# Output projection for four batches at a time, and the threshold search started within the previous tile's extraction

**Profile.** How to read it: one execution, slowest core, us unless ns; L and a number is a source line. 1 busy time by engine, 2 the same in 40 slices (tenths; PEclk the granted TensorE clock), 3 DMA queues, 4 the chain that set the end, 5 groups by cost and what they waited for, 6 DMA issues and landing times. The chain is left out here.

```text
span 4753.0 us, 64430 instructions
## 1 busy us (share of the span) xinstructions
PE 4372.9 (92%) x19386; PEld 2359.9 (50%) x19386; DVE 2836.4 (60%) x6599; ACT 1947.6 (41%) x4308; POOL 493.0 (10%) x412
## 2 busy tenths in 40 slices
PE   7999999999999999999999488888599999999998
PEld 4544445444455445444545244444355555555555
DVE  6446447445464464474454478888556666666665
ACT  2333333323333333333233466666245555555554
POOL 1001001001010010010010112121220000000000
PEclk9999999999999999999999699999799999999999
DMA  3000000000000000000000200000321111111110
GB/s 123 17 20 11 27 13 9 27 20 17 17 14 17 20 11 27 11 10 27 20 10 6 99 23 32 27 33 24 109 68 33 33 33 33 33 33 33 33 33 9
DMA packets 73137, 141.85 MB, mean 30 GB/s; under 512 B 7449, under 2 KB 10749, under 8 KB 71764
## 3 DMA queue, kind: packets, MB, share of 16 engines
q1 hardware_dynamic: 72916, 139.19, 9.5%
HBM read 119.51 MB, written 19.66 MB: 29 GB/s over the span
## 5 line engine op out<-in xcount | busy, mean ns | idle before, releaser
L329 ACT ACTIVATE a_p<-a_p,a_low 100x361 f32<-100x361 f32 x512 | 302.0, 590 | 574.6 <-DVE a_low L491 574.2
L660 PE MATMUL a_av<-a_wo,a_qo 128*100 128x512 f32 x1024 | 446.7, 594 | 2.4 <-DVE a_qo L474 1.3
L588 PE MATMUL a_pj<-a_xT,a_wq 128*128 128x400 f32 x1024 | 371.5, 508 | 20.8 <-DVE a_qo L466 20.0
L633 PE MATMUL a_sc<-a_kn,a_qo 128*100 128x361 f32 x1024 | 366.2, 481 | 22.1 <-DVE a_low L491 22.1
L887 ACT ACTIVATE b_sgn<-b_w_raw,b_nt 128x2048 bf16<-128x2048 f32 x150 | 300.0, 2000 | 183.0 <-DVE b_nt L1002 136.4
L606 PE MATMUL a_pj<-a_wk,a_cT 128*121 128x512 f32 x768 | 353.8, 604 | 18.3 <-ACT a_cT L260 11.4
L1201 PE MATMUL b_o<-b_w_out,b_hT 128*128 128x512 f32 x800 | 352.3, 598 | 18.9 <-DVE b_y L1071 18.9
L1924 PE MATMUL c_pj<-c_wvT,c_cT 128*121 128x512 f32 x768 | 352.2, 594 | 0.0
L284 ACT COPY a_pT<-a_tb 121x300 f32<-121x300 f32 x256 | 101.8, 398 | 603.6 <-PE a_tb L641 603.6
L622 PE MATMUL a_pj<-a_wv,a_cT 128*121 128x512 f32 x768 | 346.2, 594 | 0.0
L1921 PE MATMUL c_pj<-c_cT,c_wkT 128*128 128x361 f32 x1024 | 343.4, 473 | 0.0
(11 more groups left out here) (240 smaller groups left out, 6998.9 us busy)
## 6 DMA issues: line engine op xcount, KB each, us to landing
a_c_in<-in_ctx_dram SPq DMA_DIRECT2D x32, 484.0 KB
c_c_in<-in_ctx_dram SPq DMA_DIRECT2D x32, 484.0 KB
c_f_in<-in_L_ffn_factors_dram SPq DMA_DIRECT2D x8, 1024.0 KB, 5.6
a_c_in<-in_ctx_dram SPq DMA_DIRECT2D x32, 238.0 KB
c_c_in<-in_ctx_dram SPq DMA_DIRECT2D x32, 238.0 KB
a_x_in<-in_x_dram SPq DMA_DIRECT2D x8, 800.0 KB
a_x_res<-in_x_dram SPq DMA_DIRECT2D x32, 200.0 KB
x<-a_x_res SPq DMA_DIRECT2D x32, 200.0 KB
```

The costliest lines, as they stand in the source:

```text
L329: nc.scalar.activation(p[:, r, 0:E], p[:, r, 0:E], ACT.Exp, bias=low[:, r:r + 1], scale=-1.0, accum_out=tot[:, r:r + 1]).then_inc(exp_set, 1)
L588: last = nc.tensor.matmul(pj_bank(part, u)[:, 0:GT], wq[:, c, h * HD:(h + 1) * HD], xT[:, c, :], start=c == 0, stop=c == DC - 1)
L633: nc.tensor.matmul(sc[r % 2][0:S, 0:E], qo[:, h, j * S:(j + 1) * S], kn[:, j % 2, i, :], start=True, stop=True).then_inc(s_full, 1)
L660: last = nc.tensor.matmul(av[0:S, :], qo[:, h, j * S:(j + 1) * S], wo[:, h, :], start=h == 0, stop=h == NH - 1)
```

**Timings so far.**

| what | before |
|---|---|
| time, median of 3 runs | 4763.23 us (4762.74 to 4763.54) |
| profiled execution, its own time | 4755.19 us |
| its span | 4753.0 us |
| PE busy | 4372.9 us, 92% |
| DVE busy | 2836.4 us, 60% |
| ACT busy | 1947.6 us, 41% |
| stage 1, about 0 to 2625 us | PE busy 558.16 of 600 us from 1200 to 1800, DVE 323.30, ACT 191.75 |
| stage 2, tiles from about 2740 to 3380 us | PE busy 108.35 of 120 us from 3100 to 3220, DVE 97.70, ACT 77.62 |
| stage 3, from about 3460 us | PE busy 999.33 of 1000 us from 3600 to 4600 |

**Computes.**

```python
def _L0_xattn_ref(...):
    q = _rmsnorm((x @ Wq + bq) by heads, qn_w)      # 16 heads
    k = _rmsnorm((ctx @ Wk + bk) by heads, kn_w)    # 4 heads, each for 4 query heads
    v = (ctx @ Wv + bv) by heads
    probs = softmax(q @ k.T * scale + mask)
    return (probs @ v, heads side by side: 100 x 2048) @ Wo

def _L0_ffn_ref(x, W_syn, b_syn, W_out, b_out, gamma, beta):
    z = x_flat @ ternary_quant(W_syn).T + b_syn
    k = max(1, int(N * (1.0 - TARGET_SPARSITY)))    # 204 of 2048
    topv, _ = jax.lax.top_k(z, k)
    thresh = topv[:, -1:]
    hidden = jnp.where(z >= thresh, jax.nn.relu(z), 0.0)
    out = hidden @ ternary_quant(W_out).T + b_out
    return layernorm(x + out, gamma, beta)

x = x + _L0_xattn_ref(_layernorm(x), ctx, ...)
x = x + _L0_ffn_ref(_layernorm(x), ...)
```

**Patch.** In the first stage the output projection is computed transposed, for four batches together: for each of the four blocks of 128 output columns ("oT"), 16 matmuls with the weights as the stationary operand and 400 columns moving; the block is evicted, transposed back for each batch ("o") and added to the residual, which is now loaded and stored for four batches at once. All this stands at the group's end; two of the next group's query projections are placed around the last transposition. The evicted block shares its buffer with the normalised input.

In the second stage the first three thresholds of tile t+1 are set within `extract` of tile t, so two counts and the verifying pass follow them on ScalarE; the order on VectorE changes with it. The verification accepts a row where two values equal the threshold. The last threshold step is reduced by one count, and is zero where the count is off by at most one. The residue of the diff (buffers, semaphores, numbering of the banks) is left out here.

```diff
@@ -96,8 +96,6 @@
                 todo.append(("PV", *before))
             if ahead:
                 todo += fill_b[i]
-            if i == 0 and j:
-                todo.append(("out", j - 1))
             if i == 0 and ahead:
                 todo.append(("K", n, 0))
             todo += [("T", j, i, 0), ("T", j, i, 1)]
@@ -105,9 +103,9 @@
     if part == 1:
         todo += queries[0]
     todo.append(("PV", GB - 1, KV - 1))
-    if part == 1:
-        todo += queries[1]
-    return todo + [("out", GB - 1)]
+    queries_first, queries_next = (queries[1][:1], queries[1][1:]) if part == 1 else ([], [])
+    todo += [("oT", 0), ("oT", 1), ("o", 0), ("oT", 2), ("o", 1), ("oT", 3), ("o", 2)]
+    return todo + queries_first + [("o", 3)] + queries_next
 
 
 def phase_a(nc, x, ctx, mask, Wq, bq, Wk, bk, Wv, bv, Wo, qn_w, kn_w, x1):
@@ -125,7 +123,9 @@
         msk = sb("mask", [S, E])
         ident, ones = sb("ident", [P, P]), sb("ones", [P, P])
 
-        x_in, xn = sb("x_in", [S, GB, D]), sb("xn", [S, GB, D])
+        x_in, xn_oT = sb("x_in", [S, GB, D]), sb("xn_oT", [P, GB * D])
+        xn = xn_oT[0:S, :].rearrange("p (j d) -> p j d", j=GB)
+        oT = xn_oT[:, 0:DC * GT].rearrange("p (c s) -> p c s", c=DC)
         stats, mv, rstd = sb("stats", [S, GB, 6]), sb("mv", [S, GB, 2]), sb("rstd", [S, GB])
         xT = sb("xT", [P, DC, GT])
...
@@ -188,8 +189,8 @@
                 sp.dma_start(c_in[:, k, 0:2, :], ctx[bass.ds(b, 1), 0:2 * EW, :].rearrange("o (c p) d -> p (o c) d", p=EW)).then_inc(c_ld[k], 16)
                 sp.dma_start(c_in[0:rows, k, 2, :], ctx[bass.ds(b, 1), 2 * EW:E, :].rearrange("o p d -> (o p) d")).then_inc(c_ld[k], 16)
 
-            def load_residual(b, k):
-                sp.dma_start(x_res[:, k, :], x[bass.ds(b, 1), :, :].rearrange("o s d -> (o s) d")).then_inc(r_ld[k], 16)
+            def load_residual(g):
+                sp.dma_start(x_res[:], x[bass.ds(g * GB, GB)].rearrange("b s d -> s b d")).then_inc(r_ld, 16)
 
             sp.wait_ge(pad_set, 2)
...
@@ -217,11 +217,11 @@
                     if j == 1 and part == 1:
                         sp.wait_ge(xn_set, g * GB + GB)
                         sp.dma_start(x_in[:], x[bass.ds(g * GB + GB, GB)].rearrange("b s d -> s b d")).then_inc(x_ld, 16)
-                    sp.wait_ge(av_free, avn.at(part, g, ("out", j)) + 2)
-                    sp.dma_start(x1[bass.ds(b, 1), :, :].rearrange("o s d -> (o s) d"), x_res[:, k, :]).then_inc(r_st[k], 16)
-                    sp.wait_ge(r_st[k], (g * 2 + j // 2 + 1) * 16)
-                    if part == 1 or j < GB - 2:
-                        load_residual(b + 2, k)
+                sp.wait_ge(res_set, (g + 1) * DC)
+                sp.dma_start(x1[bass.ds(g * GB, GB)].rearrange("b s d -> s b d"), x_res[:]).then_inc(r_st, 16)
+                sp.wait_ge(r_st, (g + 1) * 16)
+                if part == 1:
+                    load_residual(g + 1)
 
             def ctx_used(part, g, j):
 
@@ -474,12 +474,21 @@
                     nc.vector.tensor_copy(qo[:, i * HPK:(i + 1) * HPK, j * S:(j + 1) * S],
                                           av[:, 0:HPK * S].rearrange("p (h s) -> p h s", h=HPK)).then_inc(av_free, 1)
 
-                def evict_out(j):
-
-                    dve.wait_ge(av_full, avn.at(part, g, ("out", j)) + 1)
-                    dve.wait_ge(r_ld[j % 2], (g * 2 + j // 2 + 1) * 16)
-                    nc.vector.tensor_tensor(x_res[:, j % 2, :], av[0:S, :], x_res[:, j % 2, :],
-                                            ALU.add).then_inc(av_free, 1)
+                def evict_out(c):
+                    key = ("oT", c)
+                    dve.wait_ge(pj_full, pjn.at(part, g, key) + 1)
+                    nc.vector.tensor_copy(oT[:, c, :], pj_bank(part, key)[:, 0:GT]).then_inc(pj_free, 1)
+
+                def add_out(c):
+
+                    b = c % 2
+                    if c == 0:
+                        dve.wait_ge(r_ld, (g + 1) * 16)
+                    dve.wait_ge(t_full[b], tn[b].at(part, g, ("o", c)) + 1)
+                    at = x_res[:, :, c * P:(c + 1) * P]
+                    nc.vector.tensor_tensor(at, tb[b][0:S, :].rearrange("p (j d) -> p j d", j=GB), at, ALU.add).then_inc(t_free[b], 1)
+                    dve.wait_ge(t_free[b], tn[b].at(part, g, ("o", c)) + 1)
+                    dve.sem_inc(res_set, 1)
 
                 for j in range(GB):
...
@@ -534,8 +543,6 @@
                             else:
                                 evict_keys(part, g, j + 1, 3)
                         normalise(i, 1)
-                        if i == 0 and j:
-                            evict_out(j - 1)
                         if i == 0 and ahead:
                             evict_key(part, g, j + 1, 0, n)
                         evict_probs(part, g, j, i, 1)
@@ -547,7 +554,11 @@
                 if part == 1:
                     evict_x(1, g)
                 evict_pv(GB - 1, KV - 1)
-                evict_out(GB - 1)
+                evict_out(0)
+                for c in range(1, DC):
+                    evict_out(c)
+                    add_out(c - 1)
+                add_out(DC - 1)
 
             passes(dve, body)
...
@@ -651,15 +662,25 @@
                         last = nc.tensor.matmul(av[:, 0:HPK * S], v[:, j % 2, e, i * HD:(i + 1) * HD],
                                                 pT[:, e, :, :], start=e == 0, stop=e == EN - 1)
                     last.then_inc(av_full, 1)
-                elif kind == "out":
-                    _, j = u
-                    if part == 1 and j == 0:
+                elif kind == "oT":
+                    _, c = u
+                    if part == 1 and c == 0:
                         pe.wait_ge(o_in, 16 * O_LOADS)
-                    pe.wait_ge(av_free, avn.at(part, g, u) + 1)
+                    pe.wait_ge(pj_free, pjn.at(part, g, u) + 1)
                     for h in range(NH):
-                        last = nc.tensor.matmul(av[0:S, :], qo[:, h, j * S:(j + 1) * S], wo[:, h, :], start=h == 0,
+                        if c == 0 and h == NH - HPK:
+                            pe.wait_ge(av_free, avn.at(part, g, ("PV", GB - 1, KV - 1)) + 2)
+                        last = nc.tensor.matmul(pj_bank(part, u)[:, 0:GT], wo[:, h, c * P:(c + 1) * P], qo[:, h, :], start=h == 0,
                                                 stop=h == NH - 1)
-                    last.then_inc(av_full, 1)
+                    last.then_inc(pj_full, 1)
+                elif kind == "o":
+                    _, c = u
+                    b = c % 2
+                    pe.wait_ge(pj_free, pjn.at(part, g, ("oT", c)) + 3)
+                    pe.wait_ge(t_free[b], tn[b].at(part, g, u))
+                    for j in range(GB):
+                        last = nc.tensor.transpose(tb[b][0:S, j * P:(j + 1) * P], oT[:, c, j * S:(j + 1) * S], ident[:])
+                    last.then_inc(t_full[b], 1)
 
             for u in orders[0]:
...
@@ -902,12 +924,12 @@
 
             def tile(t, k, prev, prev2, more_z, more_ln):
                 evaluate(t, k, 0)
+                evaluate(t, k, 1)
                 if prev:
                     verify(t - 1, 1 - k)
-                evaluate(t, k, 1)
+                evaluate(t, k, 2)
                 if more_ln:
                     ln_root(t + 2)
-                evaluate(t, k, 2)
                 if prev:
                     evict_hidden(t - 1, 0)
...
@@ -1001,35 +1023,45 @@
                 nc.vector.tensor_scalar(step_w[:], zsd[:], -1.0 / (N * DENSITY), None, ALU.mult).then_inc(u_a, 1)
                 nc.vector.scalar_tensor_tensor(nt[:], zsd[:], -QUANTILE, zmv[:, 0:1], ALU.mult, ALU.subtract).then_inc(t_set, 1)
 
-            U_STEPS = EVALS
+            U_STEPS = EVALS + 2
 
             def next_try(t, e):
 
                 link = linked(dve, u_a, t * U_STEPS + (1 + e))
                 dve.wait_ge(e_set, t * EVALS + (e + 1))
                 link(nc.vector.tensor_scalar(off[:], esum[:], 0.5 * DAMP[e], (N / 2 - AIM) * DAMP[e], ALU.mult, ALU.add))
+                if e == EVALS - 2:
+                    link(nc.vector.tensor_scalar(near[:], off[:], -DAMP[e], DAMP[e], ALU.max, ALU.min))
+                    link(nc.vector.scalar_tensor_tensor(off[:], off[:], 1.0, near[:], ALU.mult, ALU.subtract))
                 nc.vector.scalar_tensor_tensor(nt[:], off[:], step_w[:], nt[:], ALU.mult, ALU.add).then_inc(t_set, 1)
 
-            def extract(t, k):
+            def extract(t, k, more_z):
 
                 link = linked(dve, thr_a, t * 4)
                 dve.wait_ge(e_set, t * EVALS + EVALS)
                 link(nc.vector.tensor_scalar(cut[:], nt[:], -1.0, None, ALU.mult))
+                link(nc.vector.tensor_scalar(idx[:], esum[:], -0.5, TOPK - N / 2, ALU.mult, ALU.add), wait=False)
+                if more_z:
+                    first_try(t + 1)
                 link(nc.vector.scalar_tensor_tensor(below[:], z[k], cut[:], z[k], ALU.is_lt, ALU.mult), wait=False)
```

(50 more changed lines are left out.)

**Estimate beforehand.** It took TensorE, which never waits long, to bound the first stage and VectorE's order to set the second stage's tile. The first stage's -64 us and the second's 25 us won gave -89 us, about 4674 us, range 4640 to 4715.

**Outcome.** New time over old: 1.0135, so slower.

The kernel after took 4827.2 us (4820.48 to 4827.9, four runs) beside 4762.98 us (4761.89 to 4763.54): the ratio is 1.0135, 95% interval 1.012 to 1.015, 64 us slower. The profiled execution has a span of 4817.9 us, 64.9 more than before.

What follows compares the result with a forecast made beforehand.

Steps and rivals of the forecast that it cites:

- the strongest way to the other side: Second stage: one row outside the window of eight sends one tile into the fallback, giving 4789 us; slower had chance 0.04.
- The reason given for the branch: Second stage's threshold search: the changed last step leaves one row outside the window of eight, so the fallback runs.
- The size of the branch: Second stage's fallback: 25 rounds of two passes over 2048 columns at 2.3 us each, about 115 us for one tile.
- The projection: First stage's output projection on TensorE: 43.0 us a group in place of 55.3, 98 us less over 8 groups.
- Transposes and the exposed wait: First stage, given back: 128 transposes, 21 us, and TensorE's wait for the evicted context in 24 more batches, 24 us.
- The last store's 3 us: End of the first stage: the last store is four times as large and costs about 3 us.
- The queries' start: First stage, group's end: VectorE's eviction before the second query projection wins some 2 us back 7 times, 14 us.
- The first stage as a whole: Sum of the first stage's terms: -98 + 21 + 24 - 14 + 3 = -64 us.
- The second stage: VectorE's new order cuts TensorE's 39.3 us wait for the normalised input in 22 tiles; 25 us taken as won.

**Why the prediction was wrong.**

It forecast 4674 us and named as the strongest way to the other side that one row misses the search and one tile goes into the branch, 4789 us. That way came, and the time was 4827.2 us. The gains that it summed are mostly there; its chance of 4% for a slower kernel and its reason for the branch were wrong. That 4789 lies near the measured time is in part luck: the 38 us between them are 17 for a branch that was priced too low and some 21 for gains that were put too high.

**The main cause: the first stage's new output projection rounds otherwise, one row of the seventh tile then fails the search for its threshold, and the branch that repairs it costs 132 us.** With the projection computed for four batches and nothing else changed, the kernel took 4844.5 us and ran the branch, 90 us more than the kernel before on the same chip; with the same projection and every first threshold shifted by 0.000001 of a row's deviation it took 4715.1 us and didn't, 48 us less than the kernel before on its chip. With everything changed, 4692.6 us were measured once the last step moved each threshold by 0.01 of a count more, against 4822.7 us with the old last step, on the same chip. The rounding itself wasn't measured; it is what is left, since the projection alone brings the branch and leaves the search untouched.

How the row fails is argued, and the two small shifts bear it out. The search aims at a count of 199.5, which a count of whole values never meets, except where the threshold equals a value: the sign of zero is zero, the count is half, and at 199.5 the distance to the aim is zero, up to rounding. The threshold stays, the last count is half too, no rank from 1 to 8 equals it, and the row is verified as bad, by the old test and by the new one. A search worked out in float32 from the reference's own hidden values finds such a row in that tile: row 861 of 3200, counted from 0, counts 199.5 at its third and fourth threshold, and leaves it only by its last digit. With the hidden values summed in double precision the same row counts 199 there and never a half. The chip's own counts weren't read out, so which row it is there stays open, as does how many rows of other inputs would do the same.

**The reason given for the branch was wrong.** The prediction put it down to the reduced last step leaving a row outside the window of eight, the largest values below the threshold among which the 204th is picked. The old last step put back left the branch in (4822.7 us), and the new last step alone in the old kernel brought none (4784.2 us). The step that failed is that the projection was taken for a pure change of order and shape: it was priced by its columns, and that its sums may round otherwise was not thought of, though a branch on exact counts stood behind it. The sum of the forecast has nothing for it, and it took 132 us.

**The size of the branch was too low.** 25 rounds of two passes at 2.3 us were called 115 us. TensorE stood for 132.3: the 25 rounds run from 2849.12 to 2975.61 us in the trace, 126.5 us or 5.06 each, with gaps between the passes. The copy ahead, a last maximum and the second masking of the hidden values come on top, less what TensorE still did at the start.

**The projection: right.** 98 us were forecast for 400 columns in place of 512, and its busy time fell by 98.4 us (446.7 to 348.3).

**Transposes and the exposed wait: right.** 21 us of transposes were forecast and 19.2 came; 24 us of waiting for the evicted context ahead of the first key projection, and 18.6 came (11.4 to 30.0; with a load's wait that was there before, 18.3 to 37.2). The last store's 3 us were 3.6: from its issue to the second stage's first load 6.45 us pass in place of 2.89.

**The queries' start: wrong, by 22 us.** 14 us were to be won since VectorE evicts a query earlier. That wait did fall, from 20.8 to 9.4 us over the stage. But behind the second query ScalarE comes to the turn of its loop and changes from Square to Sqrt, for which it loads another table. The kernel before, at a group's end (start, duration, work, idle before):

```profile
1351.96 13.90 PE L660 MATMUL a_av<-a_wo,a_qo 128*100 128x512 f32 x32
...
1352.16 0.59 ACT L294 ACTIVATE a_sq<-a_pj,a_bq 128x400 f32<-128x400 f32 x1 [2.09 <-PE a_pj L588]
...
1355.71 1.28 ACT L319 ACT_TABLE_LOAD   x1 [2.96 <-issue]
```

The load of the table, 1.28 us after 2.96 us without a releaser, passed under the 13.9 us projection. In the kernel after, the projection stands ahead of both queries:

```profile
1337.04 0.59 ACT L294 ACTIVATE a_sq<-a_pj,a_bq 128x400 f32<-128x400 f32 x1 [2.53 <-PE a_pj L599]
...
1343.18 1.28 ACT L319 ACT_TABLE_LOAD   x1 [5.54 <-issue]
1344.47 0.59 ACT L319 ACTIVATE a_rs<-a_ssb,a_k_eps 128x400 f32<-128x400 f32 x1
...
1345.21 1.67 PE L607 MATMUL a_ssb<-a_sq,a_ones 128*128 128x400 f32 x2 [3.18 <-ACT a_rs L319]
```

ScalarE's last Square starts at 1337.04, the table is loaded from 1343.18, and TensorE waits 3.18 us for the root; over the stage that wait went from 6.2 to 25.2 us. What fills the 5.54 us ahead of the load, the change of table or the loop's turn, the profile doesn't tell, and no run tried it. So the queries' start lost 7.6 us (27.0 to 34.6) where 14 were forecast as won. The Trainium skill, ScalarE: Activation LUTs, section What ACT_TABLE_LOAD costs, puts a load at about 1283 ns and a drain of some 1380 ns beside it; the load's 1.28 us agree, and the drain can't be told apart in the idle time here. The first stage as a whole, where -64 us were forecast: -98.4 + 19.2 + 18.9 + 7.6 + 3.6 = -49.1 us, against 47.9 us between the starts of the second stage, and 48 us for the projection alone with the shifted start (4715.1 beside 4763.2). The close agreement is partly chance. Smaller shifts are left out of the sum (the queries' matmuls are busy 2.6 us longer, the product with the values 3.1), and from one profile to the next the start of the second stage scatters: 2629.6 to 2640.3 us in three with the old projection, 2590.9 to 2595.0 in five with the new one, so the gain is 35 to 49 us.

**The second stage: right in direction, 25 us forecast, 18 by the trace.** The new order of the search alone took 4736.1 us beside 4763.2 (ratio 0.9925 to 0.9967), and saved 0.73 us a tile. The wait on which the forecast rested did fall: TensorE waited 39.3 us for the normalised input in the stretch of 21 tiles (the prediction says 22), and 21.5 us in the same stretch with the new order; its wait for VectorE ahead of the second product rose in return, from 18.9 to 21.1 us. The prediction missed why VectorE is faster: a threshold step, 0.94 us in nearly every tile before, no longer runs into a GpSimd operation and takes 0.22 us, 0.72 less. How much of the 0.73 is due to this and how much to the steps moved into the extraction wasn't tried. The two extra operations of the new last step cost nothing in the new order (25.3 us a tile with and without) and 1.2 us a tile in the old order.

**The range.** 4640 to 4715 would have held the kernel without the branch, 4692.6 us. It was drawn as if it were all but certain that no row fails.

**What to carry to other kernels.**

Where a kernel has a branch that depends on exact values, any change that alters rounding upstream can change which inputs take it: price the branch by the trace and give it a real chance, whatever the change was meant for. A search that aims between two whole counts has a fixed point where its threshold equals a value; a hundredth of a count added to the last step took 130 us from this kernel, for this input. And a long stretch of work at a loop's turn hides more than the wait one sees behind it: list what other engines do under it before moving it.

**What the runs showed of the hardware.**

VectorE's small step with two SBUF operands waited for a GpSimd operation that had begun before it, to within 0.02 us of its end (0.94 us in place of 0.22, in 24 of 125 steps), and two operations added in that place cost 1.2 us a tile in place of 0.3. The Trainium skill, SBUF — State Buffer, section Who interferes with whom, says that such an instruction contends with a GpSimd one that reads SBUF; its words on an exclusive lock in which the order of issue decides agree with these ends, and with the 0.16 and 0.22 us where GpSimd started later. In one place the trace doesn't show that order: with the two operations added to the old kernel, a step that starts 0.03 us ahead of GpSimd's operation in the profile took 1.31 us and ended with it.

The same sums, once with the weights moving and once with them as the stationary operand and the result transposed back, gave values that differ enough to send a row onto another path. Only the effect was seen, not the digits, and whether the exchange of the operands or the transposition makes the difference wasn't tried.

The granted clock beside TensorE's idle time (us, busy time of PE, PEld, DVE, ACT and POOL, granted clock, share of the DMA engines, GB/s):

```profile
2860.00:2980.00 120.00, 0.00 (x0) 0.00 (x0) 110.46 (x72) 0.00 (x0) 0.00 (x0) 0.50 0.00 0
2980.00:3100.00 120.00, 111.71 (x405) 54.63 (x406) 100.37 (x229) 82.83 (x104) 24.16 (x19) 0.98 0.10 31
```

In the 120 us without a matmul it was 0.50, which is 1.2 of 2.4 GHz, and in the 120 us behind them 0.98 again. Beyond the idle time itself the branch cost little: the 24 tiles took 740.7 us with it and 608.0 with a hundredth of a count added, 132.7 apart, of which 132.3 are TensorE's wait.
